# Decoder layer: four projections as float32r products, norms on ScalarE, residues on GpSimd

### What does this kernel compute?

```python
x = x + attn(layernorm(x))          # 16 heads of 16, rope, phi = elu+1, causal linear attention
x = x + xattn(layernorm(x), ctx)    # rmsnorm(h) @ W_in.T + b_in, plus a decayed sum of rmsnorm(ctx)
x = x + moe(layernorm(x))           # 8 experts, each takes its top 224 tokens, gelu, 256 -> 1024 -> 256
# attn: q, k, v = h @ Wq.T, h @ Wk.T, h @ Wv.T ; y = (phi(q) . cumsum(phi(k) v)) / max(phi(q).cumsum(phi(k)), eps)
#       return y @ Wo.T
```

### What was edited?

Each projection becomes three float32r products: high part by high part, high by low, low by high. The weights are split once (ScalarE copies to float32r, VectorE subtracts). The flipped tokens are split in each slot: ScalarE copies the high part; the low part is subtracted by VectorE for xnT and by GpSimd for yT and x1nT, which need a whole copy beside the high one. The three norms are applied by ScalarE with scale `rstd` and bias `shifted` = -mean * rstd, which GpSimd computes. The context factor `cxr` is no longer multiplied into `hp` but is the scale of the copy of `dep`.

```diff
 # GpSimd
+                pool.wait_ge(rstd_ready[n], b + 1)
+                pool.sem_inc(pool_passed, 1)
+                pool.tensor_scalar(shifted[:, n, j:j + 1], mv[:, n, j, 0:1], rstd[:, n, j:j + 1], -1.0, ALU.mult, ALU.mult).then_inc(shifted_ready[n], 1)
+            def residue(lo, whole, hi, ready, n, p, done):
+                flat = "p k t -> p (k t)"
+                pool.wait_ge(ready, n)
+                pool.tensor_tensor(lo[:, p].rearrange(flat), whole[:, p].rearrange(flat), hi[:, p].rearrange(flat).bitcast(F32),
+                                   ALU.subtract).then_inc(done, 1)
             def slot(k, j):
+                if has(k - 1):
+                    residue(yT_lo, yT, yT_hi, yT_ready, k, (j + 1) % 2, yT_lo_ready)
...
+                if has(k - 1):
+                    residue(x1nT_lo, x1nT, x1nT_hi, x1nT_ready, k, (j + 1) % 2, x1nT_lo_ready)
 ...
-                    pool.tensor_scalar(hp[0:T, j, :], cx[:, j, 0:D], cxr[:, j:j + 1], None, ALU.mult).then_inc(cxn_ready, 1)
-                    pool.wait_ge(cxn_ready, k + 1)
-                    pool.tensor_tensor(hp[0:T, j, :], hp[0:T, j, :], ginit[:], ALU.mult).then_inc(hp_ready, 1)
+                    pool.tensor_tensor(hp[0:T, j, :], cx[:, j, 0:D], ginit[:], ALU.mult).then_inc(hp_ready, 1)
 # ScalarE
+            def normalise(n, b, r, dst):
+                act.wait_ge(shifted_ready[n], b + 1)
+                act.sem_inc(act_passed, 1)
+                act.activation(dst, xs[:, b, :], ACT.Identity, scale=rstd[:, n, r:r + 1], bias=shifted[:, n, r:r + 1]).then_inc(n_ready[n], 1)
...
+                    act.wait_ge(cxr_ready, k)
+                    act.activation(dep[0:T, p, :], tp[1][0:T, 0:T], ACT.Copy, scale=cxr[:, (j + 3) % STEP:(j + 3) % STEP + 1]).then_inc(dep_ready, 1)
...
+                    normalise(2, b, r, xr[:, r, 0:D])
+                if has(k - 1):
+                    normalise(1, k - 1, (j + 3) % STEP, xn[:, 1, (j + 3) % STEP, :])
...
                     act.wait_ge(t2_full, k)
+                    act.activation(x1nT_hi[:, p].rearrange("p k t -> p (k t)"), tp[0][:, 0:KD * T], ACT.Copy).then_inc(x1nT_hi_ready, 1)
                     act.activation(x1nT[:, p].rearrange("p k t -> p (k t)"), tp[0][:, 0:KD * T], ACT.Copy).then_inc(x1nT_ready, 1)
...
+                    normalise(0, k + 2, (j + 2) % STEP, xn[:, 0, (j + 2) % STEP, :])
...
                     act.wait_ge(pv_full, k + 1)
+                    act.activation(yT_hi[:, p].rearrange("p k t -> p (k t)"), mm[0][:, 0:KD * T], ACT.Copy).then_inc(yT_hi_ready, 1)
                     act.activation(yT[:, p].rearrange("p k t -> p (k t)"), mm[0][:, 0:KD * T], ACT.Copy).then_inc(yT_ready, 1)
 # TensorE
-                    need(pe, yT_ready, k)
+                    need(pe, yT_hi_ready, k)
                     need(pe, sm_ready, k * 4)
-                    for c in range(KD):
-                        last = pe.matmul(sc[2][0:T, 0:D], yT[:, (j + 1) % 2, c, :], wo[:, c, :], start=(c == 0), stop=(c == KD - 1))
-                    last.then_inc(wo_full, 1)
+                    for w in (wo_hi, wo_lo):
+                        for c in range(KD):
+                            pe.matmul(sc[2][0:T, 0:D], yT_hi[:, (j + 1) % 2, c, :], w[:, c, :], start=(w is wo_hi and c == 0), stop=False)
...
-                    pe.matmul(mm[0][0:T, 0:2 * D], xnT[:, p, 0, :], wqkv[:, 0, 0:2 * D], start=True, stop=False)
+                    for c in range(KD):
+                        pe.matmul(mm[0][0:T, 0:2 * D], xnT_hi[:, p, c, :], wqkv_hi[:, c, 0:2 * D], start=(c == 0), stop=False)
+                    for c in range(KD):
+                        pe.matmul(mm[0][0:T, 0:2 * D], xnT_hi[:, p, c, :], wqkv_lo[:, c, 0:2 * D], start=False, stop=False)
+                if has(k - 1):
+                    need(pe, yT_lo_ready, k)
+                    for c in range(KD):
+                        last = pe.matmul(sc[2][0:T, 0:D], yT_lo[:, (j + 1) % 2, c, :], wo_hi[:, c, :], start=False, stop=(c == KD - 1))
+                    last.then_inc(wo_full, 1)
...
-                    pe.matmul(mm[1][0:T, 0:D], xnT[:, p, 0, :], wqkv[:, 0, 2 * D:3 * D], start=True, stop=False)
-                    pe.matmul(mm[0][0:T, 0:2 * D], xnT[:, p, 1, :], wqkv[:, 1, 0:2 * D], start=False, stop=True).then_inc(qk_full, 1)
+                    need(pe, xnT_lo_ready, k + 2)
+                    for c in range(KD):
+                        last = pe.matmul(mm[0][0:T, 0:2 * D], xnT_lo[:, p, c, :], wqkv_hi[:, c, 0:2 * D], start=False, stop=(c == KD - 1))
+                    last.then_inc(qk_full, 1)
+                    for c in range(KD):
+                        pe.matmul(mm[1][0:T, 0:D], xnT_hi[:, p, c, :], wqkv_hi[:, c, 2 * D:3 * D], start=(c == 0), stop=False)
...
+                    need(pe, x1nT_lo_ready, k)      # at the end of the slot, ahead of the context product
+                    for c in range(KD):
+                        pe.matmul(mm[1][0:T, 0:D], x1nT_lo[:, p, c, :], win_hi[:, c, :], start=False, stop=False)
 # VectorE (its three normalise calls are gone)
...
+                if has(k + 1):
+                    token_residue(k + 1, (j + 1) % 2)   # xnT_lo = tp[0] - xnT_hi, then_inc xnT_lo_ready
...
```

More of the change, by code:

```diff
@@ L169, in decoder_layer @@
         wqkv = sb("wqkv", [128, KD, 3 * D])
+        wqkv_hi = sb("wqkv_hi", [128, KD, 3 * D], F32R)
+        wqkv_lo = sb("wqkv_lo", [128, KD, 3 * D], F32R)
         wo = sb("wo", [128, KD, D])
+        wo_hi = sb("wo_hi", [128, KD, D], F32R)
+        wo_lo = sb("wo_lo", [128, KD, D], F32R)
         win = sb("win", [128, KD, D])
+        win_hi = sb("win_hi", [128, KD, D], F32R)
+        win_lo = sb("win_lo", [128, KD, D], F32R)
         gres = sb("gres", [128, KD])
@@ L193, in decoder_layer @@
         rstd = sb("rstd", [T, 3, STEP])
+        shifted = sb("shifted", [T, 3, STEP])
         xn = sb("xn", [T, 2, STEP, D])
-        xnT = sb("xnT", [128, 2, KD, T])
+        xnT_hi = sb("xnT_hi", [128, 2, KD, T], F32R)
+        xnT_lo = sb("xnT_lo", [128, 2, KD, T], F32R)
         rot_a = sb("rot_a", [T, 2, 2 * D])
@@ L211, in decoder_layer @@
         yT = sb("yT", [128, 2, KD, T])
+        yT_hi = sb("yT_hi", [128, 2, KD, T], F32R)
+        yT_lo = sb("yT_lo", [128, 2, KD, T], F32R)
         x1nT = sb("x1nT", [128, 2, KD, T])
+        x1nT_hi = sb("x1nT_hi", [128, 2, KD, T], F32R)
+        x1nT_lo = sb("x1nT_lo", [128, 2, KD, T], F32R)
         x2nT = sb("x2nT", [128, 2, KD, T])
@@ L297, in decoder_layer @@
         rstd_ready = [sem(f"rstd_ready_{i}") for i in range(3)]
+        shifted_ready = [sem(f"shifted_ready_{i}") for i in range(3)]
+        yT_hi_ready, yT_lo_ready, x1nT_hi_ready, x1nT_lo_ready = (
+            sem(n) for n in ("yT_hi_ready", "yT_lo_ready", "x1nT_hi_ready", "x1nT_lo_ready"))
+        win_hi_ready = sem("win_hi_ready")
+        wqkv_hi_ready, wqkv_lo_ready, xnT_lo_ready = sem("wqkv_hi_ready"), sem("wqkv_lo_ready"), sem("xnT_lo_ready")
         n_ready = [sem(f"n_ready_{i}") for i in range(3)]
@@ L312, in decoder_layer @@
             sem(n) for n in ("rt_full", "logit_read", "lmax_ready", "lexp_ready", "prob_ready"))
-        dve_chain, dve_passed, pool_passed = sem("dve_chain"), sem("dve_passed"), sem("pool_passed")
+        dve_chain, dve_passed, pool_passed, act_passed = sem("dve_chain"), sem("dve_passed"), sem("pool_passed"), sem("act_passed")
         len_ready, len_summed, place_ready, consts_ready, vzero_ready, win_ready, ident_ready, tables_ready = (
@@ L485, in _ @@
             act.activation(ident_b[:], ident, ACT.Copy).then_inc(ident_ready, 1)
+            def normalise(n, b, r, dst):
+                act.wait_ge(shifted_ready[n], b + 1)
+                act.sem_inc(act_passed, 1)
+                act.activation(dst, xs[:, b, :], ACT.Identity, scale=rstd[:, n, r:r + 1], bias=shifted[:, n, r:r + 1]).then_inc(n_ready[n], 1)
             def slot(k, j):
+                if isinstance(k, int) and k == SLOT0:
+                    normalise(0, k + 2, (j + 2) % STEP, xn[:, 0, (j + 2) % STEP, :])
+                    act.wait_ge(ld_qkv, 16)
+                    for c in range(KD):
+                        act.activation(wqkv_hi[:, c, 0:2 * D], wqkv[:, c, 0:2 * D], ACT.Copy).then_inc(wqkv_hi_ready, 1)
                 if has(k + 1):
@@ L490, in slot @@
                     act.wait_ge(t1_full, k + 2)
-                    act.activation(xnT[:, p].rearrange("p k t -> p (k t)"), tp[0][:, 0:KD * T], ACT.Copy).then_inc(xnT_ready, 1)
+                    act.activation(xnT_hi[:, p].rearrange("p k t -> p (k t)"), tp[0][:, 0:KD * T], ACT.Copy).then_inc(xnT_ready, 1)
+                if isinstance(k, int) and k == -1:
+                    for c in range(KD):
+                        act.activation(wqkv_hi[:, c, 2 * D:3 * D], wqkv[:, c, 2 * D:3 * D], ACT.Copy).then_inc(wqkv_hi_ready, 1)
+                if isinstance(k, int) and k == 0:
+                    act.wait_ge(ld_w, 16 * W_LOADS)
+                    act.activation(wo_hi[:], wo[:], ACT.Copy).then_inc(win_hi_ready, 1)
```

(92 more changed lines are left out.)

5 lines of the change are left out of this document (removed).

### What does the profiler show before the change?

The page is one execution under the profiler, slowest core; times in us unless marked ns, Lnnn a source line. Parts: engine busy times, 40 slices in busy tenths (PEclk is TensorE's granted clock), DMA queues, the critical chain, the costliest instruction groups (busy, mean ns, idle before and its releaser), DMA issues.

```text
span 367.4 us, 7233 instructions
## 1 busy us (share of the span) xinstructions
PE 298.3 (81%) x2283; PEld 222.3 (61%) x2283; DVE 279.7 (76%) x772; ACT 183.3 (50%) x495; POOL 160.1 (44%) x214
## 2 busy tenths in 40 slices
PE   2497999999999999999998561116599999999992
PEld 1144556666656666566565440113289999999992
DVE  2848799899998999989988726779428777887761
ACT  2114454445544445455554124571067897777950
POOL 2214574456645575456744400000523467555343
PEclk9859999999999999999999955556989999999998
DMA  7999001110111011110100000000115797777522
GB/s 238 261 297 320 4 12 54 53 21 31 51 50 50 12 38 50 50 49 1 50 25 28 25 27 14 0 1 0 29 50 183 216 264 183 239 238 202 132 25 25
DMA packets 23440, 33.09 MB, mean 90 GB/s; under 512 B 2440, under 2 KB 18572, under 8 KB 23308
## 3 DMA queue, kind: packets, MB, share of 16 engines
q1 hardware_dynamic: 20572, 29.08, 26.2%
q0 software_dynamic: 2848, 3.75, 5.8%
HBM read 27.26 MB, written 5.56 MB: 89 GB/s over the span
## 4 chain that ended last, share of the span: by engine, by line
PE 48%; DVE 24%; POOL 8%; ACT 8%; issue 8%; DMA 2%; POOLq 1%; DVEq 0%; ACTq 0%
POOL rot L435 5%; PE mm L733 4%; PE mm L822 4%; PE sc L808 4%; PE sc L810 4%; PE sc L809 4%; PE mm L824 4%; PE mm L823 4%; DVE phi L1019 3%; PE sc L741 3%; DVE hits L1062 3%; PE mm L661 3%; PE mm L746 3%; PE mm L681 3%; ACT neg L532 3%
## 5 line engine op out<-in xcount | busy, mean ns | idle before, releaser
L477 POOL DMA_INDIRECT out<-yo,idx x16 | 33.2, 2077 | 44.7 <-DVE yo L1151 42.5
L419 POOL TENSOR_SCALAR spread<-mv 112x1 f32<-112x1 f32 x48 | 13.8, 287 | 86.3 <-DVE mv L914 85.2
L461 POOL DMA_INDIRECT xg<-rows,idx x16 | 18.9, 1179 | 48.6 <-DVE idx L1122 42.8
L822 PE MATMUL mm<-w_hi,h_hi 128*112 128x256 f32 x128 | 36.5, 285 | 0.1
L1143 DVE TENSOR_TENSOR h_lo<-h_raw,h_hi 128x448 fp32r<-128x448 f32 x32 | 20.0, 625 | 21.5 <-ACT h_hi L586 21.4
L808 PE MATMUL sc<-x_hi,w_hi 128*128 128x224 f32 x128 | 35.8, 280 | 0.4 <-DVE x_lo L1130 0.4
L809 PE MATMUL sc<-x_lo,w_hi 128*128 128x224 f32 x128 | 35.9, 280 | 0.0
L810 PE MATMUL sc<-x_hi,w_lo 128*128 128x224 f32 x128 | 35.9, 280 | 0.0
L823 PE MATMUL mm<-w_lo,h_hi 128*112 128x256 f32 x128 | 35.7, 279 | 0.0
L824 PE MATMUL mm<-w_hi,h_lo 128*112 128x256 f32 x128 | 35.7, 279 | 0.0
L1014 DVE TENSOR_TENSOR sm<-sc,tab 112x448 f32<-112x448 f32 x64 | 35.5, 616 | 0.2
(11 more groups left out here) (183 smaller groups left out, 816.1 us busy)
## 6 DMA issues: line engine op xcount, KB each, us to landing
w1s<-w SPq DMA_DIRECT2D x8, 1024.0 KB, 6.9
w2s<-w SPq DMA_DIRECT2D x8, 1024.0 KB, 5.5
cx<-ctx_patches SPq DMA_DIRECT2D x16, 224.0 KB, 2.8
rows<-xr SPq DMA_DIRECT2D x16, 115.5 KB, 1.9
out<-xs SPq DMA_DIRECT2D x16, 112.0 KB, 2.4
xs<-x SPq DMA_DIRECT2D x3, 448.0 KB, 9.1
b2r<-b SPq DMA_DIRECT2D x1, 896.0 KB, 13.6
wqkv<-wqkvT SPq DMA_DIRECT2D x1, 768.0 KB, 5.5
```

What stands on the lines that cost most here:

```text
L477: pool.indirect_dma_start(out_rows, bass.IndirectOffsetOnAxis(ap=idx[:, h, e:e + 1], axis=0), yo[:, e % EU, h, :], None, compute_op=ALU.ad ...
L822: pe.matmul(got, h_hi[:, c, t], w2_hi[:, s, c, :], start=(c == 0), stop=False)
```

### How fast was the old version?

| what | before |
|---|---|
| median of three | 369.28 us |
| profiled execution: its time / its span | 369.4 us / 367.4 us |
| TensorE matmul busy, whole span | 298.3 us, 81% |
| VectorE / ScalarE / GpSimd busy | 279.7 / 183.3 / 160.1 us |
| stretch 103 to 166 us (63 us): TensorE, VectorE, ScalarE, GpSimd busy | 61.02 / 57.59 / 31.26 / 34.71 us |
| granted TensorE clock there | 1.00 |
| chain that ended last, share of the span | PE 48%, DVE 24%, POOL 8%, ACT 8%, issue 8% |

### Faster or slower?

Slower: a run takes 9.7% more time than it did.

The changed kernel took 404.62 us in the median (402.99 to 407.08) against 369.45 us before: a ratio of 1.097, with a 95% interval of 1.093 to 1.101, so 35 us slower. The forecast was the right side (slower), but 382 us with 392 us as its upper end.

A forecast was written before the change was run, and what follows sets the result against it. The prediction took a loop through all engines to bound each 11.6 us batch slot; a longer norms' path adds about 0.75 us over 15 slots, 11 us, plus 2 us in the prologue, giving 382 us, range 363 to 392.

The forecast's parts named there:

- TensorE's saving stays off the path: Batch stage: cheaper TensorE and VectorE would save about 1.2 us a slot only if nothing else were tight.
- x1 comes 0.7 us later: Batch slot: token residue (about 0.4 us) and the later end of the output projection delay x1 and its variance 0.7 us.
- Each extra ScalarE pass costs 0.36 to 0.4 us: ScalarE ahead of neg: two normalisations and one more copy, each about 0.36 to 0.4 us, behind the late variance.
- neg starts 0.6 to 1.2 us later: ScalarE in the batch slot: neg starts 0.6 to 1.2 us later, taken as about 0.75 us over 15 slots, 11 us.
- the feature map itself: Batch slot: the prediction listed the feature map in the loop through all engines but gave it no change in time.
- the clock was taken as given: TensorE: the prediction priced its matmuls and slots without any term for a changed clock.
- Nothing was counted behind the batch stage: After the batch stage: the prediction placed the change in the batch stage, plus the prologue, with no term for later parts.
- 2 us for the prologue: Prologue, before the batch slots: splitting the weights was to add 2 us.
- The way to the other side: Batch stage: GpSimd's powers get quicker, ScalarE keeps up, TensorE's saving of about 0.9 us a slot comes through: 358 us.

### Why was the prediction right in direction and wrong in size?

The prediction said that TensorE and VectorE get cheaper but that the path of the norms (x1, its variance, GpSimd's powers, ScalarE's norms, then neg and the feature map) grows by about 0.75 us a slot, 11 us in all, and 2 us in the prologue: 382 us, at most 392. Measured: 404.62 us, 35 us more than before.

**The main cause.** In the batch stage everything hangs on one loop through all engines, once per slot, and both halves of the change lengthen it: a slot at full clock went from 11.6 to 13.1 or 13.2 us. TensorE waits longer in it, and its granted clock fell in 7 of 15 slots, where before it was low in the first alone. The 7 slots together took 16 us more than 13.1 us each; the batch stage grew by 31 us, so about half of its growth is waits at full clock and half is the clock. Without these 16 us the profiled execution of 407.08 us would have taken an estimated 391 us, just inside the forecast's range: the clock, which the sum left out, is what took the time beyond it. With the projections in float32 again and the norms left on ScalarE the kernel took 374.44 us with slots of 11.8 us; with the norms back on VectorE and the float32r products kept, 378.64 to 393.14 us with slots of 12.2 us. Neither half alone gives the 1.5 us a slot: 0.14 and 0.6 us. (Both of these kernels keep the context factor in the copy of `dep`.) Of the rest, 0.46 us is the feature map, which was slow only with both halves together.

Point by point:

- *TensorE's saving stays off the path.* Right. TensorE's busy time in a slot at full clock fell from 11.29 to 10.73 us, and VectorE's from 10.64 to 10.17, and none of it shortened a slot.
- *x1 comes 0.7 us later* (token residue ahead of it, output projection complete only after the first query-key products). Right in size, 0.84 us from the feature map's end: 0.22 us up to qn, then the residue of 0.38 us, and 0.23 us more of waiting for the projection. x1 waited for the projection last, so the residue by itself did not set its start. Finishing the projection first and putting the residue behind the statistics, with nothing taken away, gave 390.66 us, 14 us back, but about 13 us of that are fewer slots at the low clock. At full clock a slot became 0.4 us shorter, 0.3 of it through a quicker feature map (0.95 instead of 1.24 us), since TensorE now waited 0.76 us for the residue.
- *Each extra ScalarE pass costs 0.36 to 0.4 us.* Right for the extra copy (0.35 us), wrong for the norms: one takes 0.60 us for 256 columns. The estimate was scaled from neg (0.63 us for 512 columns, no per-partition operand), and left out that a norm has two. In the trace the copy of `dep` went from 0.264 to 0.354 us when it got a scale operand. The Trainium skill (ScalarE: Activation LUTs, "What ACT_TABLE_LOAD costs") gives 186 ns plus 0.833 ns a column and about 93 ns for each such operand; by that page a norm is an estimated 0.585 us, and the trace agrees with 0.60.
- *neg starts 0.6 to 1.2 us later.* Relative to the feature map of the slot before it was 1.1 us later (0.84 for x1, 0.28 for the chain from the power to neg): at the upper end, where the sum took 0.75, which is below the middle of its own 0.6 to 1.2.
- *A step that failed by omission: the feature map itself.* The sum left its 0.78 us alone. Moving the context factor out of `hp` turned GpSimd's work into one product of two tensors, and with both halves of the change that product starts 0.02 us before VectorE's feature map, which then took 1.24 us. In every fourth slot of the same kernel the feature map started first, took 0.69 us, and the slot was 12.6 us long. With that product moved to the next slot the feature map took 0.69 us in every slot, slots at full clock fell from 13.1 to 12.6 us, and the kernel took 398.81 us. The Trainium skill (GPSIMD Engine Reference, "8. Key points") says that GpSimd shares its SBUF interfaces with VectorE and contends with instructions that have two SBUF inputs; the trace agrees, 1.24 against 0.69 us.
- *The step that failed with the largest size: the clock was taken as given.* The sum has no term for it, and it was 16 us. Before, every slot but the first ran at 1.00, TensorE's wait ahead of the key sums being 0.34 us; after, that wait is 1.50 us in most slots and 7 slots run in part at 1.2 GHz. The Trainium skill (TensorE: Matmul & The Clock Gate, Part 1) says that the throttled clock is the default and activity releases it. The runs agree in part: with 16 useless matmuls in that wait the kernel got 6.7 us faster though it did more, and low slots went from 7 to 4 in the one execution of each that was profiled. Which gaps make the clock fall is not settled: with x1 early and the product moved that wait was still 0.84 us and no such slot fell, while with the norms on VectorE it was 0.75 us and 6 slots fell. These two kernels ran on different chips, and whether that matters was not tried.
- *Nothing was counted behind the batch stage.* From the last rotation to the end it is 5.9 us more (182.3 against 176.4), with the float32 projections and ScalarE's norms 4.5 us more, and with the norms on VectorE 2.0 us less. So this part belongs to the norms on ScalarE and their `shifted` operation. It lies before the routing search: from the last rotation to the search it is 38.6 us against 32.1, behind that 143.7 against 144.4. There no other batch fills the engines, each norm's chain is one GpSimd operation longer, and the granted clock was 0.67 instead of 0.80. How it divides between chain and clock stays open. VectorE's table conversions hold GpSimd up there in the kernel before as well (a power of 1.30 us instead of 0.57, after a `spread` of 1.22 us instead of 0.22), so they account for little of it.
- *2 us for the prologue.* Too much by a little: the first rotation was 1.2 us later (15.28 against 14.08 us).

The way to the other side that the prediction named, a kernel of 358 us, did not come. Its first condition did: GpSimd's power of norm 1 took 0.67 us, before 0.93. Its second did not: ScalarE did not keep up, and neg waited for ScalarE's own work.

### What carries over to other kernels?

In a pipeline where all engines are tied into one loop per step, write out the loop's stretches and put every added operation into it, those that "unload" a busy engine too: here two engines got cheaper and the step 1.5 us longer. Price what a moved operation will run beside, and what kind of operands it gets. When a change opens waits on TensorE, count its clock as part of the price: the order of two operations was worth 14 us here, nearly all of it clock. With that order changed and GpSimd's product moved too, the kernel still took 1.038 times as long as the one before.

### What did the runs show of the hardware?

- VectorE and GpSimd, each with an operation of two SBUF inputs at the same time: in the slots shown the one that started later was held up, the other was not. In the changed kernel GpSimd's product started at 126.43 and took its 0.72 us, the feature map at 126.45 and took 1.24 us instead of 0.69. With the norms on VectorE the feature map started first and took 0.69 us, and the product 1.14 us:

```profile
117.35 0.69 DVE L1106 SCALAR_TENSOR_TENSOR phi<-rot,ex 112x512 f32<-112x512 f32 x1 [0.37 <-ACT ex L572]
117.49 1.14 POOL L473 TENSOR_TENSOR hp<-cx,ginit 112x256 f32<-112x256 f32 x1
```

  In the kernel before, GpSimd's operation beside the feature map had one whole tensor as input and a factor per partition. It started 0.24 us ahead and took 0.95 us, and the feature map took 0.78 us: against 0.69 us it was held up by an estimated 0.09 us.

- The granted clock fell to 0.77 to 0.88 over whole slots although TensorE was never idle for more than about 1.5 us at a stretch in them. A slot of 13.2 us became one of up to 16.2 us, since TensorE's stretches of the loop take longer: on the chain of waits the key sums took 1.19 instead of 0.68 us and the 16 matmuls behind them 1.64 instead of 0.89.
- The same kernel spread by 14.5 us from one execution to the next (378.64 to 393.14 us with the norms on VectorE, at mean granted clocks of 0.919 and 0.874), where the kernel before spread by 4 to 7.
